# A transformer block on one core: the first three loads of heads issued during the projections, with two buffers there, and the rows of maxima moved in two transfers instead of six

### What is the reference?

```python
mod = (_silu(c) @ wmod).reshape(B, 6, 1, -1)
sa, ca, ga, sb, cb, gb = (mod[:, 0], mod[:, 1], mod[:, 2], mod[:, 3], mod[:, 4], mod[:, 5])
# ga and gb are kept at least 0.25 away from zero
h = _layernorm(x) * (1 + ca) + sa
# attention: q, k, v projections, per head softmax(q k^T / sqrt(8) + mask) v, then Wo and bo
x = x + ga * attention(h)
h = _layernorm(x) * (1 + cb) + sb
# feed-forward: shared gated unit plus the expert of the router's largest logit, times sigmoid(logit)
x = x + gb * feed_forward(h)
```

### What was edited?

In the batch loop of `setup`, after the stores of batches 0, 1 and 2, the sync engine waits for the stores of batch 0 and issues one load each: the global quad of unit 0, its local quad, and the global quad of unit 1. The tiles of parts and of values exist twice and alternate over the batches, each with semaphores of its own. The parts of the maxima are laid out so that the three rows of one side of the array are neighbours, and go in one transfer of three rows; a quad has two such transfers. The steps on the other engines and their order stay.

```diff
     return work[:, u * UNIT + UH * S // 4:u * UNIT + UH * S // 2].bitcast(BF16)
+def values_of(work, u):
+    return work[:, u * UNIT + UH * S // 2:(u + 1) * UNIT].rearrange("p (t h w) -> p t h w", t=TPB, h=UH)
+LOADS = 16 * (2 * (len(Q_RUNS) + len(K_RUNS)) + 1)
+def load_unit(sp, work, q_parts_d, k_parts_d, v_d, s_load, s, quad):
+    b, u = s // NU, s % NU
+    cols = slice(b * S, (b + 1) * S)
+    pairs = slice(2 * quad, 2 * quad + 2)
+    for tile, parts_d, runs in ((q_of(work, u), q_parts_d, Q_RUNS), (k_of(work, u), k_parts_d, K_RUNS)):
+        tile = tile.rearrange("p (h s) -> p h s", h=UH // 2)
+        heads = parts_d.rearrange("(g p f) i d s -> g f p i d s", p=2, f=2)[u + NU * quad]
+        for f in range(2):
+            row = f * ROWS
+            for i0, i1 in runs:
+                end = row + (i1 - i0) * D
+                sp.dma_start(tile[row:end, pairs, :],
+                             heads[f, :, i0:i1, :, cols].rearrange("p i d s -> (i d) p s")).then_inc(s_load[u][quad], 16)
+                row = end
+    vals = v_d[b].rearrange("p (t h w) -> p t h w", t=TPB, h=H)
+    h0 = 4 * (u + NU * quad)
+    sp.dma_start(values_of(work, u)[:, :, 4 * quad:4 * quad + 4, :], vals[:, :, h0:h0 + 4, :])\
+        .then_inc(s_load[u][quad], 16)
 def setup(nc, sem, psum, work, x, x_sb, wqT, wkT, wvT, bo, bo_sb, cT, wmod, ident, identb, masks, mod_cols,
-          mod_rows, q_parts_d, k_parts_d, v_d):
+          mod_rows, q_parts_d, k_parts_d, v_d, s_load):
     at = [UNIT * NU]
...
         return a
-    q_parts = part(2 * NPART * S // 2).bitcast(BF16).rearrange("p (w i s) -> p w i s", w=2, i=NPART)
-    v_sb = part(TPB * H * VW).rearrange("p (t h w) -> p t h w", t=TPB, h=H)
+    both_parts = [part(2 * NPART * S // 2).bitcast(BF16).rearrange("p (w i s) -> p w i s", w=2, i=NPART) for _ in range(2)]
+    both_v = [part(TPB * H * VW).rearrange("p (t h w) -> p t h w", t=TPB, h=H) for _ in range(2)]
     wq_sb, wk_sb, wv_sb = part(E), part(E), part(E)
...
     s_vproj, s_v = sem("v_projected"), sem("v_copied")
-    s_stored = [sem("q_parts_stored"), sem("k_parts_stored")]
-    s_vstored = sem("v_stored")
+    s_stored = [[sem(f"{x}_parts{i}_stored") for i in range(2)] for x in "qk"]
+    s_vstored = [sem(f"v{i}_stored") for i in range(2)]
     s_half = sem("constants_half")
...
         def _(sp):
-            for s in (*s_stored, s_vstored):
-                sp.sem_inc(s, 16)
             xv = x.rearrange("b (t p) e -> b p t e", p=P)
...
                 cols = bass.ds(b * S, S)
+                q_parts, v_sb = both_parts[b % 2], both_v[b % 2]
                 for w, parts_d in enumerate((q_parts_d, k_parts_d)):
                     sp.wait_ge(s_parts[w], b * 2 + 2)
                     for i in range(NPART):
-                        sp.dma_start(parts_d[:, i, :, cols], q_parts[:, w, i]).then_inc(s_stored[w], 16)
+                        sp.dma_start(parts_d[:, i, :, cols], q_parts[:, w, i]).then_inc(s_stored[w][b % 2], 16)
                 sp.wait_ge(s_v, b * 2 + 4)
                 sp.dma_start(v_d[bass.ds(b, 1)].rearrange("o p n -> (o p) n"),
-                             v_sb.rearrange("p t h w -> p (t h w)")).then_inc(s_vstored, 16)
+                             v_sb.rearrange("p t h w -> p (t h w)")).then_inc(s_vstored[b % 2], 16)
+                if b < 3:
+                    for s in s_stored:
+                        sp.wait_ge(s[0], 16 * NPART)
+                    sp.wait_ge(s_vstored[0], 16)
+                    u, quad = ((0, 0), (0, 1), (1, 0))[b]
+                    sp.wait_ge(s_ones[u], 1)
+                    load_unit(sp, work, q_parts_d, k_parts_d, v_d, s_load, u, quad)
         @block.gpsimd
...
             def step(b):
+                q_parts, v_sb = both_parts[b % 2], both_v[b % 2]
                 def first(w):
-                    act.wait_ge(s_stored[w], b * 16 * NPART + 16)
+                    if b > 1:
+                        act.wait_ge(s_stored[w][b % 2], b // 2 * 16 * NPART)
                     for n, cols in halves(w):
...
                 first(1)
-                act.wait_ge(s_vstored, b * 16 + 16)
+                if b > 1:
+                    act.wait_ge(s_vstored[b % 2], b // 2 * 16)
                 for c in range(2):
...
             norm(0)
-            dve.memset(v_sb[:, :, :, D:VW], 1.0)
+            for v_sb in both_v:
+                dve.memset(v_sb[:, :, :, D:VW], 1.0)
             dve.wait_ge(s_x, 16 * (B - 1))
             def step(b):
+                q_parts = both_parts[b % 2]
                 def rest_of(n, w, cols):
...
                 pe.matmul(psum[:, b % 2, :], c_bc[:, b, :], wmod_sb[:, 2 * E:6 * E], start=True, stop=True).then_inc(s_rows, 1)
-    return [(s, B * 16 * NPART + 16) for s in s_stored] + [(s_vstored, B * 16 + 16)]
+    return [(s, B // 2 * 16 * NPART) for of in s_stored for s in of] + [(s, B // 2 * 16) for s in s_vstored]
...
         k_rep.append(k_of(work, u).rearrange("p (h s) -> p h s", h=UH // 2))
-        part(UH * S // 2)
-        v_u.append(part(TPB * UH * VW).rearrange("p (t h w) -> p t h w", t=TPB, h=UH))
+        v_u.append(values_of(work, u))
+        part(UNIT)
     probs = [part(4 * HALF).rearrange("p (h s) -> p h s", h=4) for _ in range(NPROBS)]
     o_sb = [part(S) for _ in (G, L)]
     maxes = [part(4 * 12).rearrange("p (h n) -> p h n", h=4) for _ in (G, L)]
     left = [part(4 * TPB).rearrange("p (h t) -> p h t", h=4) for _ in (G, L)]
-    m_parts = [part(NPART * 4 * TPB // 2).bitcast(BF16).rearrange("p (i h t) -> p i h t", i=NPART, h=4) for _ in (G, L)]
+    m_parts = [part(NPART * 4 * TPB // 2).bitcast(BF16).rearrange("p (f i h t) -> p f i h t", f=2, i=NPART, h=2)
+               for _ in (G, L)]
     zero = part(4 * TPB).rearrange("p (h t) -> p h t", h=4)
...
     s_dense_w, s_dense_steps, s_blank = sem("dense_weights_in"), sem("dense_weights_gated"), sem("blank_rows_out")
-    LOADS = 16 * (2 * (len(Q_RUNS) + len(K_RUNS)) + 1)
-    ROWS_IN = 16 * 2 * NPART
+    ROWS_IN = 16 * 2
     order = plan()
...
         def _(sp):
-            def load(s, quad):
-                b, u = s // NU, s % NU
-                cols = slice(b * S, (b + 1) * S)
-                pairs = slice(2 * quad, 2 * quad + 2)
-                for tile, parts_d, runs in ((q_rep[u], q_parts_d, Q_RUNS), (k_rep[u], k_parts_d, K_RUNS)):
-                    heads = parts_d.rearrange("(g p f) i d s -> g f p i d s", p=2, f=2)[u + NU * quad]
-                    for f in range(2):
-                        row = f * ROWS
-                        for i0, i1 in runs:
-                            end = row + (i1 - i0) * D
-                            sp.dma_start(tile[row:end, pairs, :],
-                                         heads[f, :, i0:i1, :, cols].rearrange("p i d s -> (i d) p s"))\
-                                .then_inc(s_load[u][quad], 16)
-                            row = end
-                vals = v_d[b].rearrange("p (t h w) -> p t h w", t=TPB, h=H)
-                h0 = 4 * (u + NU * quad)
-                sp.dma_start(v_u[u][:, :, 4 * quad:4 * quad + 4, :], vals[:, :, h0:h0 + 4, :])\
-                    .then_inc(s_load[u][quad], 16)
             def rows(s, quad):
                 u = s % NU
                 sp.wait_ge(s_mrows[quad], s + 1)
-                for i in range(NPART):
-                    for f in range(2):
-                        row = f * ROWS + KS + i
-                        sp.dma_start(q_rep[u][row:row + 1, 2 * quad:2 * quad + 2, :],
-                                     m_rows[quad][(2 * i + f) * 2 * TPB:(2 * i + f + 1) * 2 * TPB, :])\
-                            .then_inc(s_m[quad], 16)
-            load(0, G)
-            load(0, L)
+                for f in range(2):
+                    row = f * ROWS + KS
+                    sp.dma_start(q_rep[u][row:row + NPART, 2 * quad:2 * quad + 2, :],
+                                 m_rows[quad][f * NPART * 2 * TPB:(f + 1) * NPART * 2 * TPB, :]).then_inc(s_m[quad], 16)
+            def load(s, quad):
+                load_unit(sp, work, q_parts_d, k_parts_d, v_d, s_load, s, quad)
             for s, value in s_setup_stored:
                 sp.wait_ge(s, value)
             for name, w in (("wo", woT), ("wr", wrT), ("wg", wgT), ("wu", wuT)):
                 sp.dma_start(dense_w[name][:, :], w).then_inc(s_dense_w, 16)
             sp.dma_start(dense_w["wd"][:, :, :], wdT.rearrange("(c p) e -> p c e", p=P)).then_inc(s_dense_w, 16)
-            load(1, G)
             rows(0, G)
...
                 pool.wait_ge(s_max[quad], s + 1)
-                m = maxes[quad][:, :, 0:TPB]
+                m = maxes[quad][:, :, 0:TPB].rearrange("p (f h) t -> p f h t", f=2)
+                rest = left[quad].rearrange("p (f h) t -> p f h t", f=2)
+                none = zero.rearrange("p (f h) t -> p f h t", f=2)
+                parts = [m_parts[quad][:, :, i] for i in range(NPART)]
                 if s > 0:
                     pool.wait_ge(s_mrows[quad], s)
                 n = splits[0]
```

(20 more changed lines are left out.)

### What did one profiled run look like?

One profiled execution on the slowest core, in us unless ns is written; L12 is line 12 of the kernel. 1 busy time (PEld: TensorE's weight loads), 2 busy tenths in 40 slices (PEclk: granted clock), 3 DMA queues, 4 the chain that ended last, 5 costly groups with the idle time before them and its releaser, 6 DMA issues. The chain is left out here.

```text
span 641.4 us, 15929 instructions
## 1 busy us (share of the span) xinstructions
PE 506.6 (79%) x6076; PEld 304.5 (47%) x6076; DVE 403.5 (63%) x978; ACT 318.3 (50%) x509; POOL 192.7 (30%) x278
## 2 busy tenths in 40 slices
PE   1875195998989989899898998969887807889930
PEld 1443042354453544545444453456655507888920
DVE  6692095775848759497683971058889734655517
ACT  0565000765757567485674758735554303545510
POOL 7432761000010000101001028023556523565634
PEclk9889665898999989999898999968899857999975
DMA  6165970612133220322202300074100142222218
GB/s 172 50 222 184 189 127 26 111 51 58 33 72 70 70 57 18 71 67 70 69 7 69 69 4 4 1 269 125 34 19 33 47 71 58 84 77 76 83 47 240
DMA packets 64971, 51.37 MB, mean 80 GB/s; under 512 B 26096, under 2 KB 49648, under 8 KB 64896
## 3 DMA queue, kind: packets, MB, share of 16 engines
q1 hardware_dynamic: 58608, 43.26, 26.8%
q0 software_dynamic: 2592, 5.33, 2.8%
q10 hardware_dynamic: 3696, 1.77, 1.1%
HBM read 31.82 MB, written 18.12 MB: 78 GB/s over the span
## 5 line engine op out<-in xcount | busy, mean ns | idle before, releaser
L843 ACT ACTIVATE work<-psum 128x1024 f32<-128x1024 f32 (+2 forms) x224 | 187.4, 872 | 144.8 <-PE psum L964 83.7
L877 DVE TENSOR_REDUCE work<-psum 128x1 f32<-128x512 f32 (+3 forms) x320 | 180.1, 629 | 35.4 <-PE psum L1050 34.0
L1042 PE MATMUL psum<-work 56*128 56x512 bf16 (+3 forms) x384 | 101.9, 353 | 14.5 <-DMA work<-v_d 13.1
L766 POOL TENSOR_TENSOR work<-work 128x32 bf16<-128x32 f32 x16 | 4.0, 251 | 268.4 <-DVE work L883 228.7
L954 PE MATMUL psum<-work 59*128 59x512 bf16 (+3 forms) x384 | 71.4, 336 | 16.4 <-DMA work<-work 13.9
L1000 PE MATMUL psum<-work 128*9 128x512 f32 (+3 forms) x768 | 80.6, 493 | 0.3 <-ACT work L857 0.3
L1042 PEld LDWEIGHTS psum<-work 56*128 56x128 bf16 x384 | 31.1, 98 | 87.2 <-DVE work L877 64.6
L1639 POOL DMA_INDIRECT expert_d<-work x48 | 49.8, 1037 | 47.4 <-ACT work L1667 32.0
L914 DVE RECIPROCAL work<-psum 128x16 f32<-128x16 f32 x32 | 8.1, 255 | 75.4 <-PE psum L1025 75.4
L1720 PE MATMUL psum<-work 128*128 128x128 f32 x384 | 52.5, 281 | 0.0
L1720 PEld LDWEIGHTS psum<-work 128*128 128x128 f32 x384 | 48.3, 197 | 0.0
(11 more groups left out here) (197 smaller groups left out, 936.4 us busy)
## 6 DMA issues: line engine op xcount, KB each, us to landing
work<-q_parts_d SPq DMA_DIRECT2D x64, 64.0 KB
work<-gate_up_dram SPq DMA_DIRECT2D x1, 4096.0 KB, 14.3
work<-sorted_d SPq DMA_DIRECT2D x48, 64.5 KB, 1.9
q_parts_d<-work SPq DMA_DIRECT2D x12, 256.0 KB, 3.0
k_parts_d<-work SPq DMA_DIRECT2D x12, 256.0 KB, 3.0
work<-q_parts_d SPq DMA_DIRECT2D x32, 96.0 KB
work<-k_parts_d SPq DMA_DIRECT2D x32, 96.0 KB
v_d<-work SPq DMA_DIRECT2D x4, 576.0 KB, 3.9
```

The lines of the kernel that those rows point to most:

```text
L843: act.activation(dst, src, ACT.Exp).then_inc(s_exp, 1)
L877: dve.tensor_reduce(maxes[G][:, SIDE[h], first:first + by * (count - 1) + 1:by], bank[:, 0:count * cols].rearrange("p (c k) -> p c k", c=c ...
L1042: mm = pe.matmul(bank[:, to:to + cols], q_rep[u][products(f), p, qt * P:(qt + 1) * P], k_rep[u][products(f), p, k0:k0 + cols], start=to == ...
```

### What were the times without the change?

| | |
|---|---|
| time, median of 3 runs | 646.56 us (640.67 to 649.44) |
| time of the profiled execution | 643.18 us |
| its span | 641.4 us |
| mean granted clock of TensorE | 0.894 |
| busy, of the span: TensorE, VectorE, ScalarE, GpSimd | 79%, 63%, 50%, 30% |

### What happened to the run time?

The edit saved 3.4% of the run time.

| kernel | median us (runs) | against the kernel before, ratio and 95% interval |
|---|---|---|
| before | 644.98 (4) | |
| after | 619.48 (4) | 0.966, 0.9616 to 0.9704 |

A forecast was written before the change was run, and what follows sets the result against it. The prediction took two places as bound by transfers: TensorE's 13.1 us idle before attention and 13.9 us over 7 waits for rows of maxima. Gains of 8 + 3 + 8 = 19 us from 646.6 gave 627.5 us, range 618 to 637.

The forecast's parts named there:

- the start of attention: Between setup's last store and attention's first product, TensorE idle 13.1 us; 78.8 becomes about 70.5, a gain of 8 us.
- the move of the rows of maxima: Issuing six transfers takes 4.61 us; over 7 such places TensorE waits 13.9 us.
- the first move of the rows: At the first quad, two transfers in place of six save four issues of about 0.77 us: 3 us.
- the units: Later units: shorter issuing covers each wait of about 2 us; 8 of the remaining 11 us or so counted as gain.
- mostly in time in which it waited for the next batch: In setup, the sync engine's added issuing falls mostly in its waiting time, so setup ends only 2 to 3 us later.
- the 5.9 us: Sync engine's issuing of the first quad's load; the three loads in setup were counted at about three times that.
- fully on the path: At the first quad, the whole 3 us saved in issuing the rows of maxima shortens the kernel.
- 11.14 us to spare: GpSimd's spare time before the first split of the maxima; it binds hardly at all after an 8 us shift.
- The fear: Loads delay setup's stores by 8 us and unit waits return: about 643 us; within 2% 0.21, slower 0.03.
- the other half: In the units, VectorE or a lower granted clock takes back the saved waits; part of the way to about 643 us.

### Why was the prediction right, and which of its terms were off?

The prediction was 627.5 us in a range of 618 to 637 us; 619.48 us were measured, within the range and near its lower end. The two places that it named, the start of attention and the move of the rows of maxima, are the ones that gained. But all three terms of its sum were off: 8 us at the start, 3 us at the first move of the rows and 8 us in the units were counted, and 3.2, 1.7 and 16.2 us were measured. That the total came out within the range is partly luck, as the errors went in opposite directions. Besides, the feed-forward part, which I had not counted, was 2.2 us shorter, within what it varies between the profiles (219.8 to 223.4 us).

The main cause of the measured outcome is the move of the rows of maxima in two transfers instead of six. With that alone the kernel took 624.54 us, 19.7 us less than the 644.27 us of the kernel before beside it; with the early loads alone it took 640.07 us, 4.2 us less. TensorE waited for those rows once in each of seven units, 13.9 us in all, and after the change 0.3 us. What the six transfers cost was the time to issue them one after the other on the sync engine: 4.61 us at the first quad, now 1.68 us. With four unneeded small stores put on the queue ahead of the two transfers, which delayed them by 1.39 us in the second unit, the waits were 4.4 us in all and the kernel took 625.91 us, 6.4 us more than after the change.

Not all of the 19.7 us is waiting that went away. In the profile with the move of the rows alone, TensorE's idle time was 13.7 us shorter (12.0 us in the units, 1.7 us ahead of the first score product). Some 6 us are left, and the granted clock bears on them: its mean over a run was 0.873 to 0.896 in the 13 runs of the kernel before and 0.893 to 0.907 in the four with the move of the rows alone, and one and the same kernel, that with the early loads alone, took 634.8 us at 0.906 and 647.21 us at 0.88. Whether the shorter waits brought the higher clock is not shown.

- **The start of attention: 8 us predicted, 3.2 us measured.** The prediction had the added issuing lie "mostly in time in which it waited for the next batch", so that `setup` would end only 2 to 3 us later. Its last store went out 8.7 us later (65.09 to 73.75 us). The sync engine had about 14.6 us free before, from 36.87 us, where the first early load now begins, to the end of the last store's issue at 65.68 us: 28.8 us less 14.2 us of stores. Three loads at the 5.9 us that the first load took before are 17.7 us, which overfills that by 3.1 us, about what was predicted. The step that failed is the 5.9 us: the loads took 6.7, 7.5 and 7.4 us to issue, 21.6 us together, and the stores rose from 14.2 to 15.1 us. That makes about 8 us too much, and the small gaps between the issues add up to the last 1 us. Why the loads took longer is open. Most were issued directly behind stores, but traffic alone doesn't explain it: the DMA engines were 0.90 busy around the load of 5.9 us (64 to 79 us before) and 0.89 at the end of `setup` after (64 to 76 us). With one of the three loads moved back behind `setup`, attention's first product started at 68.89 us instead of 75.62 us and the kernel took 613.24 us.
- **The first move of the rows: 3 us predicted "fully on the path", 1.7 us measured.** TensorE waited only 1.67 us for them: until 108.24 us it computed the products for the maxima of the local heads. The profile before showed that wait in the consumer's row; the saved 2.9 us of issuing could give no more than the wait.
- **The units: 8 us predicted, 16.2 us measured.** The mechanism was right, the size was not. I took off 3 us for time that would return as waits for ScalarE or VectorE, and none did: TensorE's waits for ScalarE stayed the same to 0.1 us. The whole 12.2 us of waits (13.9 less the first 1.67) fell to 0.3. Another 3.3 us are busy time of TensorE, 289.86 us before and 286.52 after, at a granted clock of 0.97 and 0.98. That part goes with the clock: in the second unit TensorE was busy 37.09 us at 0.96 before and 35.98 us at 1.00 after, in the third 35.78 and 35.76 us at 1.00 in both. What raised the clock is open. The kernel with the early loads alone kept its waits and had 286.86 us of busy time at 0.98, so it need not belong to the shorter waits and may vary from run to run.
- **GpSimd: "11.14 us to spare", of which 0.18 us were left.** The prediction took 8 us off the spare time for TensorE's earlier start. GpSimd's own work begins at the barrier, which came 7.8 us later (67.10 to 74.89 us), and the first maxima came 3.2 us earlier. It still held up nothing.
- **The fear was half right.** The prediction's way to a time that is not faster began with "the loads delay setup's own stores on the one queue, so that setup ends 8 us later", and that is what happened. It did not undo the gain, because the other half, that VectorE or a lower clock would take back the waits in the units, did not come.

The Trainium skill, "DMA: Bandwidth & Descriptors", section "Rules for kernel authors", has the rule for many small transfers: make one large one of them. The runs agree, with 19.7 us for six made into two. The same page, section "Issuing engines are not separate DMA queues", says that the sequencer's time to initiate a transfer "is usually small relative to the DMA itself". For one move of 4 KB before the change it was a third: 0.59 us to issue and 1.8 us from issue to landing, both in the median. For the six of the first move, issued one after the other, it was the larger part, and the measurement decides: they took 4.61 us (104.09 to 108.70 us), and TensorE was at work with the landed rows 1.2 us later, at 109.91 us.

### What carries over to other kernels?

Work that is to be hidden on a queue needs as much free time on that queue as it takes to issue there, and the issues can take longer there than elsewhere: 7.2 us a load in place of 5.9 us here. Add up the queue's idle time in the stretch before moving work in, leave a margin, and move only what is needed first. Where an engine waits for several small transfers, look at the time from the first issue to the last; if that is most of the wait, lay the data out so that fewer transfers carry it. And a saving is worth no more than the wait that stands in the row of the consumer: 1.67 us at the first move of the rows, not the 3 us saved at the producer.

### What was not expected of the hardware?

The time to issue a transfer differed with its form, and from one issue to the next of the same form. The views of single lines give the number of issues and their duration in ns, shortest, median and longest. The one-row moves of 4 KB with the early loads alone, in which six transfers carry the rows:

```profile
L742 SPq DMA_DIRECT2D work<-work x96: 502/590/2877, 101.7 to 382.3; - x96
```

The three-row moves of 12 KB after the change, and its loads of k parts, 32 to 96 KB each:

```profile
L742 SPq DMA_DIRECT2D work<-work x32: 697/716/2673, 100.9 to 364.3; - x32
```

```profile
L122 SPq DMA_DIRECT2D work<-k_parts_d x128: 264/307/1515, 40.2 to 335.9; - x128
```

The added one-row stores of 512 bytes to device memory:

```profile
L745 SPq DMA_DIRECT2D extra_d<-ident x64: 223/252/3086, 100.5 to 367.9; - x64
```

A move of three rows costs 0.126 us more to issue than one of a single row, and a load with 3 to 8 times its bytes costs less than half of it (0.307 against 0.716 us). So in these lines the time to issue doesn't follow the bytes. An issue of the three-row move took 0.7 us in the median and 2.67 us at the longest, and that one went out at 110.29 us, directly behind the issue of a store of 1032 KB. Why a move within the on-chip memory takes longer to issue than a load was not tried.
